# VectorE's low part of y computed behind a pair of conv channels instead of in front of it, in a Mamba-2 mixer with two MLPs

### What does this kernel compute?

```python
h = rmsnorm(hidden_states, ln1_w)
zxbcdt = h @ w_in.T                     # z, xs, Bs, Cs, dt
xBC = silu(causal_conv4(xBC) + conv_b)  # 6 groups of 128 channels
dt = softplus(dt + dt_bias)
a = dt * A                              # cumulated in chunks of 128 tokens
att = (Cc @ Bc^T) * Ldec                # in the chunk, 4 heads
Yd = att @ (Xc * dt)
Yo = Cc @ prev_state * exp(cs)
y = (Yd + Yo + D * xh) * silu(z)
h = res + y @ w_out.T
```

### What does the change do?

In the first slot of a tile (`c == 0`), `y_low` of the chunk before moves from behind `softplus_start` to behind the conv pair of channels 0 and 1. In the second slot it moves from in front of the conv pair of channels 4 and 5 to behind it. Nothing else is changed.

```diff
                 if c == 0:
                     weigh(i, c)
                     softplus_start(i.next())
-                    if not start:
-                        y_low(prev, pc)
                     soft = Softplus(i.next())
                     root = h1_root(0) if here == NT1 - 3 else None
...
                     conv_pair(i.next(), 0, soft.step)
+                    if not start:
+                        y_low(prev, pc)
                     if here == NT1 - 2:
                         normalize_pair(0, 1)
                     conv_pair(i.next(), 2, small_steps)
...
                     weigh(i, c)
                     if here == NT1 - 2:
                         normalize_pair(0, 2)
-                    y_low(prev, pc)
-
                     def root_steps():
                         root.step()
                         root.step()

                     conv_pair(i.next(), PART0, root_steps if ahead else lambda: None)
+                    y_low(prev, pc)
                     if ahead:
                         halo(i.next())
```

### What does the profiler show before the change?

The page is one execution under the profiler, slowest core; times in us unless marked ns, Lnnn a source line. Parts: engine busy times, 40 slices in busy tenths (PEclk is TensorE's granted clock), DMA queues, the critical chain, the costliest instruction groups (busy, mean ns, idle before and its releaser), DMA issues.

```text
span 1105.3 us, 15494 instructions
## 1 busy us (share of the span) xinstructions
PE 1039.5 (94%) x5074; PEld 856.1 (77%) x5074; DVE 721.7 (65%) x1402; ACT 483.1 (44%) x849; POOL 657.9 (60%) x615
## 2 busy tenths in 40 slices
PE   5799999987898999999999999999999999999995
PEld 4677877865777888878888888888888778888884
DVE  6777777768855554786466556855566585666645
ACT  4577777665733333542233345422334432334320
POOL 6443543525957776763877766739776535876500
PEclk9899999989899999999999999999999999999998
DMA  5110111212312334753533349454335734334733
GB/s 191 40 38 22 58 57 38 77 39 67 105 58 96 112 106 154 251 175 126 169 108 114 115 151 327 151 173 132 114 115 188 250 124 134 115 115 141 259 101 118
DMA packets 68038, 138.83 MB, mean 126 GB/s; under 512 B 7680, under 2 KB 14080, under 8 KB 67840
## 3 DMA queue, kind: packets, MB, share of 16 engines
q1 hardware_dynamic: 67968, 137.95, 37.1%
HBM read 99.12 MB, written 38.80 MB: 125 GB/s over the span
## 4 chain that ended last, share of the span: by engine, by line
PE 48%; DVE 4%; POOL 2%; DMA 2%; ACT 1%; issue 1%; SPq 0%; DVEq 0%; ACTq 0%
PE bank L833 29%; PE bank L907 6%; PE bank L908 6%; PE bank L909 6%; DVE a_lo L1563 1%; DMA dn_raw<-in_w_dn 1%; POOL slot_lo L1832 1%; POOL hf_lo L1857 1%; DMA out<-res 1%; DVE xf L1532 0%; DMA slot_raw<-in_w_gu 0%; PE bank L825 0%; DVE x L1543 0%; ACT hf_hi L1146 0%; DVE res L1627 0%
## 5 line engine op out<-in xcount | busy, mean ns | idle before, releaser
L1832 POOL TENSOR_TENSOR slot_lo<-slot_raw,slot_hi 128x448 fp32r<-128x448 f32 x196 | 223.8, 1174 | 110.8 <-ACT slot_hi L1115 110.7
L833 PE MATMUL bank<-hf_hi,slot_hi 128*128 128x512 f32 x700 | 275.1, 393 | 5.3 <-issue 4.9
L833 PE MATMUL bank<-hf_hi,slot_lo 128*128 128x512 f32 x700 | 273.2, 390 | 0.0
L833 PE MATMUL bank<-hf_lo,slot_hi 128*128 128x512 f32 x700 | 273.2, 390 | 0.0
L907 PE MATMUL bank<-dn_hi,a_hi 128*128 128x512 f32 x400 | 157.9, 395 | 4.8 <-DVE a_lo L1563 4.8
L833 PEld LDWEIGHTS bank<-hf_hi,slot_hi 128*128 128x128 f32 x700 | 131.8, 188 | 36.5 <-issue 6.2
L1563 DVE TENSOR_TENSOR a_lo<-araw,a_hi 128x512 fp32r<-128x512 f32 x100 | 106.9, 1080 | 79.7 <-ACT a_hi L1157 79.6
L908 PE MATMUL bank<-dn_lo,a_hi 128*128 128x512 f32 x400 | 156.4, 391 | 0.0
L909 PE MATMUL bank<-dn_hi,a_lo 128*128 128x512 f32 x400 | 156.2, 391 | 0.0
L833 PEld LDWEIGHTS bank<-hf_hi,slot_lo 128*128 128x128 f32 x700 | 131.8, 188 | 27.8
L833 PEld LDWEIGHTS bank<-hf_lo,slot_hi 128*128 128x128 f32 x700 | 131.7, 188 | 27.4 <-issue 0.5
(11 more groups left out here) (161 smaller groups left out, 1928.5 us busy)
## 6 DMA issues: line engine op xcount, KB each, us to landing
act_scratch<-prod SPq DMA_DIRECT2D x50, 512.0 KB, 2.9
araw<-act_scratch SPq DMA_DIRECT2D x100, 256.0 KB, 3.3
slot_raw<-in_w_gu SPq DMA_DIRECT2D x50, 384.0 KB, 3.9
dn_raw<-in_w_dn SPq DMA_DIRECT2D x50, 256.0 KB, 5.2
a<-in_w_gu SPq DMA_DIRECT2D x50, 128.0 KB, 3.3
xin<-in_x SPq DMA_DIRECT2D x16, 256.0 KB, 2.7
xres<-in_x SPq DMA_DIRECT2D x16, 256.0 KB, 2.6
h_scratch<-h1b SPq DMA_DIRECT2D x16, 256.0 KB, 3.0
```

The lines of the kernel that those rows point to most:

```text
L833: mm = nc.tensor.matmul(psum[:], w[slot][:, wb, k, :], h[:, xb, k, :], start=start and k == 0 and i == 0, stop=k == 1 and i == 2, skip_gro ...
L1832: G.tensor_tensor(lo[:, part], w[:, part], hi[:, part].bitcast(F32), ALU.subtract).then_inc(wt_lo, 1)
```

### How fast was the old version?

| what | value |
|---|---|
| time, median of 3 runs | 1108.57 us (1108.39 to 1109.72) |
| time of the profiled execution | 1107.01 us |
| its span | 1105.3 us |
| TensorE (PE) busy, whole span | 1039.5 us, 94% |
| VectorE (DVE) busy | 721.7 us, 65% |
| GpSimd (POOL) busy | 657.9 us, 60% |
| ScalarE (ACT) busy | 483.1 us, 44% |
| TensorE busy in 108 to 146 us of the span | 36.36 us of 38.00 |
| VectorE's idle time ahead of `y_lo_b`, for `y_hi_b`, 66 to 345 us | 36.5 us, 13 times |
| TensorE's idle time for `at_hi`, 66 to 345 us | 10.9 us, 6 times |

### What did the forecast say?

The prediction took TensorE to bound the mixer tile; some 4.4 us lost per tile over five or six tiles, about 22 us, took 1108.6 to 1130 us, range 1110 to 1142.

### Faster or slower?

The kernel now needs 2.8% more time.

The changed kernel takes 1139.62 us (1136.68 to 1141.13, 4 runs) against 1108.48 us (1107.87 to 1109.72, 4 runs): the ratio is 1.0276, 95% interval 1.0257 to 1.0295. The profiled execution took 1139.96 us with a span of 1138.2 us, 32.9 us more than the span before.

What follows compares the result with a forecast made beforehand.

Steps and rivals of the forecast that it cites:

- VectorE standing still: In the mixer's conv taps: SBUF-only VectorE work stands still while GpSimd computes; a tap took 1.26 us against 0.47.
- First slot: Pair ends near 155.2 instead of 155.42; TensorE waits 3.8 us more at out projection, saves 1.69: about +2.1 us.
- Second slot: y_lo near 173.3 against out projection at 170.06: 3.2 us wait, less the first slot's delay, say 2.3.
- The sum: Both slots of a mixer tile together: some 4.4 us lost per tile.
- Five or six like tiles: Over the mixer, the 4.4 us per tile recurs in five or six tiles: about 22 us.
- The other side: Mixer taps run beside GpSimd, second y_lo before 170.06: about 0.3 us won per tile, 1107 us; faster given 0.13.

### Why was the prediction right, and which terms were off?

**The cause.** The kernel got slower by 2.8% because `y_lo`, which TensorE waits for, was put behind six conv taps of VectorE, the first of which, with the small steps between them, stand still while GpSimd computes. TensorE, which had not waited for `y_lo` in these tiles, now waits 3.1 us for it in first slots and 1.6 in second ones, and its clock falls behind the longer waits. This was tested: with the order of the change kept, and GpSimd's `at_lo` and `mdt` held back until `y_lo` was written, the kernel took 1.0015 times the time before (0.9995 to 1.0035) instead of 1.0276. Practically the whole loss went, though `y_lo` was still behind the pair.

**VectorE standing still.** The prediction read this from one pair of rows of the kernel before, a tap of 1.26 us (against 0.47) that ended 0.28 us behind a GpSimd operation. That holds, and more broadly: in the kernel after, a tap, a step on 8 columns and a second tap took 1.27, 1.01 and 1.34 us, each up to the end of one GpSimd operation, and with two of these operations moved away the step and the second tap took 0.16 and 0.47. The kernel before had it in a step on 8 columns already: 1.01 us (148.34 to 149.35), up to the end of GpSimd's `cdec` at 149.34. A step on 8 columns that reads PSUM took 0.17 us while `cdec` was under way. The Trainium skill, page "SBUF — State Buffer", section "SBUF: two separate sides", states that GpSimd shares one pair of SBUF ports with those VectorE operations that read two SBUF inputs or run in a 2-port mode, and that whichever starts first holds the pair for its whole instruction, while the other blocks. The tap reads two tensors from SBUF, and its waiting agrees; by that rule a step on 8 columns that needs the pair waits as long as a tap does, and the 1.01 us agree, though no run shows in which mode that step runs.

**First slot.** It was said that the pair would end 0.2 us earlier than before, that TensorE would wait 3.8 us for `y_lo`, and that its wait of 1.69 us for `at_hi` would go. The wait was 3.1 us, and the other one went. The term was 0.7 us too large: against the start of the slot the pair ended about 0.7 us earlier, not 0.2, since its first tap and its first step got through at the boundaries between GpSimd's operations. Of the 1.69 us for `at_hi`, 0.7 went because ScalarE finished it so much earlier against the start of the slot (11.1 us behind the transposes of `dt` instead of 11.8); the rest lies hidden behind TensorE's new delay.

**Second slot.** 2.3 us of waiting were said, 1.64 came. That the first slot's delay would shorten it was right: with the second slot's move alone the wait was 2.3 us. The wait without that delay had been put at 3.2 us, so this term too was too large, by 0.9.

**The step that was missing: the clock.** The sum counted waits only, 4.4 us a tile; the waits came to 3.1 (3.13 + 1.64 - 1.69), and yet a steady tile lost 5.1. The other 2 us are for the most part matmuls at half speed. The granted clock was 1.00 in the kernel before across this wait-free stretch; behind TensorE's waits of 3.1 us it was 0.50 in one tile and 0.61 to 0.65 on average in the others, so that the 12 matmuls took 4.3 to 5.3 us instead of 2.79. With 12 extra matmuls put into the wait of each first slot they took 2.86 us at a clock of 1.00, and 5.6 us of the kernel's time came back. The Trainium skill, page "TensorE: Matmul & The Clock Gate", section "What's actually happening", says that the clock is either 1.2 or 2.4 GHz, that the lower one is the default, and that activity releases it; the 0.50 and 1.00 agree, and so do the 0.39 and 0.63 us that single matmuls took in the stretches between.

**The end of the mixer.** Five or six like tiles were counted. In fact four steady ones cost 5.1 us each and the first tile 4.7, the next cost nothing, and the last stretch, where GpSimd already prepares the MLP's input and weights, cost 8.0: there it had about twelve microseconds of work in a row, the taps and steps got through it one at a time, and TensorE waited 7.65 and 6.15 us. So the 22 us forecast became 31: waits too large by 1.3 us a tile, less than the slower matmuls and this stretch that were left out. That the time still lies in the range of 1110 to 1142 is in part luck, as errors of opposite sign met in the sum.

**The other side.** The faster outcome named (taps that run beside GpSimd, 1107 us) is close to what the kernel does when GpSimd is held back, 1108.4 us. Even then nothing is gained: TensorE still waits 1.42 us in first slots, about the 1.69 us that it no longer waits for `at_hi`, and the tile takes 33.4 us as before.

**What stays open.** No run shows why the clock falls behind one wait and not behind a like one. With the first slot's move alone a wait of 3.13 us left it at 1.00 and one of 3.07 us was followed by 0.61, and the same kernel took 1114 us in two runs and 1127 to 1129 in two others, at mean clocks of 0.98 and 0.97. What the change costs thus depends in part on something that these runs do not show. The extra matmuls brought back 5.6 us in first slots; the clock's share in the whole 31 us was not measured by itself.

### What carries over to other kernels?

Ahead of moving an instruction behind others, ask who waits for its result and what the ones in front really take in that stretch, not on average: a tap of 0.47 us takes 1.0 to 1.3 while GpSimd is at work. What counts is the slack of the consumer (`y_lo` ended 0.29 us ahead of the out projection), not the idle time of the engine that makes it (36.5 us of VectorE's waits for `y_hi`). And a new wait of TensorE costs more than its length where the clock falls in it or behind it: here 3.1 us of waiting brought 1.5 to 2.5 us of slower matmuls in each steady tile.

### What was not expected of the hardware?

VectorE got one instruction at a time through between back-to-back GpSimd operations, even a step on 8 columns (1.01 us instead of 0.16), and GpSimd's `at_lo` beside it grew little (1.22 instead of 1.03 us): the cost of the conflict fell almost wholly on VectorE, whose busy time grew by 27.1 us over the whole kernel while GpSimd's fell by 3.7. And with the second slot's move alone, TensorE's clock was 0.61 to 0.62 on average over the 12 matmuls behind waits of 2.3 us, in four of five tiles.
